# Shift rows turned by VectorE, a fourth bank for exponentials, and the context divided inside the attentions

## The chip, the cores and the metric

The kernel is written in Bass and runs on one core of a Trainium2 chip. The metric is the device time of one execution in microseconds. Engines: TensorE (PE, with PEld for its weight loads), VectorE (DVE), ScalarE (ACT), GpSimd (POOL) and SyncE (SP), which here does nothing but issue DMAs.

## The reference

```python
x = L0_attn_a_x                                    # (8, 512, 256) float32
x = x + attn_a(layernorm(x))                       # 16 heads of 16, causal, two attentions
x = x + ffn(layernorm(x))
x = x + attn_b(layernorm(x))
x = x + ffn(layernorm(x))

def attn_a(x):
    q, k, v = split(x @ Wqkv_w.T + Wqkv_b)
    ctx = causal_attn(q, k, v)                     # softmax(q k^T / 4, masked) v
    conv_out = conv1d(ctx, conv_w, width 3) + conv_b
    ctx2 = causal_attn(conv_out, k, v)
    return ctx2 @ out_w.T + out_b
def attn_b(x):                                     # softmax of exp(-|q - k|^2), 256 wide
    ...
def ffn(x):                                        # eight experts, relu, weighted by how often chosen
    ...
```

## The kernel before, in words

The kernel is a row of blocks, each closed by a barrier of all engines: projection of q, k and v (with a normalisation), attention 1, convolution, attention 2, output projection (with the next normalisation and the gates), the mixture of experts, the distance attention, the mixture again. The change touches attention 1 to the output projection.

An attention (`attention`, L649 on) takes 32 groups: 8 batches x 4 rings, a group being four heads of one batch. q and k stand in a ring of four buffers each. One step i of PE's loop does, unit by unit (ten units of one PSUM bank of 512 columns): the exponentials' scores of group i (`exp_scores`, L880, transposed, with the shift as an extra row), and, interleaved, the maxima's scores of group i + 2 (`max_scores`, L868). Both have a causal mask added by small matmuls (`hide`, L866). Between them stand the weighted sums of group i - 1 (`weigh`, L915). The maxima's scores lie in banks 0 to 2, the exponentials' in banks 3 to 5, unit u in bank u % 3, except that the last unit takes the second bank (`bank_of`, L461). The weighted sums lie in bank 6.

DVE reduces each unit of maxima to block maxima (L804), and these once a step to a shift a row (`shift_down`, L809). PE turns the shift into rows in bank 7 (`turn_shift`, L859, before unit 3), DVE copies them out (`shift_to_rows`, L815), and SP stores them as row 49 of the q buffer (L707). ACT takes the exponentials (L778) and, after nine of them, copies the weighted sums of the group before (L773).

SP has one queue, in this order in step i: wait until the exponentials' scores of group i - 1 are made; load k and q of group i + 3 (L541, four DMAs); store the shift rows of i + 1; load v of i + 1; wait for ACT's copy and store the weighed sums of i - 1 (L716). PE waits at the start of step i for q and k of group i + 2 and for the shift rows of i.

The softmax is divided by its sums afterwards. The row sums of a batch go through DRAM: POOL loads them (L752), DVE inverts them (L838), POOL stores them (L755). `Context.load` (L611) reads the weighed sums of a batch (`ratio`) and the inverses, spread to 16 rows a head, in four DMAs of 256 KB; POOL multiplies them (`multiply`, L635), and DVE or ACT and DVE split the quotient into two parts (`take_hi`, `take_lo`) for PE. Before, this is done for batches 0 and 1 at the end of the attention (`take_early`), and for batches 2 to 7 inside the convolution and the output projection, two batches ahead, with two pairs of buffers. In the projection, POOL also adds the bias to the residual, batch by batch (L1108), and takes the deviation for the normalisation.

## Time and profile before

| what | value |
|---|---|
| median of 3 runs | 1562.03 us (1559.16 to 1564.96) |
| the profiled execution | 1567.17 us |
| its span, first to last instruction | 1565.6 us |
| mean granted clock of TensorE | 0.93 of full |
| busy, share of the span | PE 89%, PEld 66%, DVE 63%, ACT 49%, POOL 13% |
| DVE's block maxima (L804) | 640 x 679 ns |
| ACT's exponentials (L778) | 640 x 597 ns |
| transposing matmuls of the shift (L859) | 64 x 287 ns |
| DVE's copy of the shift rows (L815) | 64 x 278 ns |
| multiplies of POOL (L635) | 32 x 1315 ns |
| bias additions of POOL (L1108) | 8 x 2386 ns |

By stage, in us from the span's start: first maxima at 115.1 and last exponential of attention 1 at about 407; convolution's matmuls from 422.3 to 497.8; attention 2 from 500.8 to 793; projection's matmuls from 805.5; the mixture from about 904.

The page gives, for each engine, the time in which an instruction was running. Matmuls are pipelined, so a busy PE may still be waiting now and then. An idle bracket at a row's end, as `[0.30 <-ACT attn_probs L778]`, says how long the engine sat idle before the row and what released it.

### The profile page before, as it was taken

The page shows a single profiled execution, that of the slowest core. Times are in us where ns is not written, and L with a number is a line of the kernel's source. Part 1 is how long each engine was busy: PE and PEld are TensorE (multiplying, and loading weights), DVE is VectorE, ACT ScalarE, POOL GpSimd, SP SyncE. Part 2 cuts the span into 40 slices and gives each one's busy share as a digit, 9 for nine tenths or more (in the row PEclk, how much of TensorE's full clock was granted, in tenths as well). Part 3 has the DMA queues.
Part 4 walks back from the last instruction along what each step waited for, and adds up shares of the span by engine and source line. Part 5 has one row for each costly group of instructions (what it writes and reads, how often), then busy time and mean ns, then how long its engine had stood idle before and what let it go on. Part 6 is the DMA issues. An engine that isn't in the chain of part 4 may idle for free. (4 is left out here: it accounts for less than half of the span.)

```text
span 1565.6 us, 31549 instructions
## 1 busy us (share of the span) xinstructions
PE 1387.1 (89%) x10596; PEld 1029.5 (66%) x10596; DVE 982.8 (63%) x1895; ACT 766.8 (49%) x1267; POOL 198.2 (13%) x224
## 2 busy tenths in 40 slices
PE   5969999999698999999945779999799999689998
PEld 4756666666376666666534558888587778468886
DVE  5757777778223777777727855565656666454444
ACT  2323767677321566767722235555443443245554
POOL 4100000000121000000026320000122221200000
PEclk9985999999799699999976889999899999789999
DMA  8994676766277466666543100000000000000000
GB/s 285 378 376 118 155 162 152 162 151 139 94 287 253 104 164 153 154 159 153 127 149 109 38 28 1 1 0 1 4 0 1 1 0 1 1 10 19 27 27 27
DMA packets 103077, 163.06 MB, mean 104 GB/s; under 512 B 10784, under 2 KB 53408, under 8 KB 101728
## 3 DMA queue, kind: packets, MB, share of 16 engines
q1 hardware_dynamic: 102112, 161.28, 36.4%
q0 software_dynamic: 896, 0.92, 0.2%
q8 instruction: 36, 0.59, 0.2%
q14 instruction: 33, 0.27, 0.1%
HBM read 94.01 MB, written 67.63 MB: 103 GB/s over the span
## 5 line engine op out<-in xcount | busy, mean ns | idle before, releaser
L778 ACT ACTIVATE attn_probs<-bank 128x512 f32<-128x512 f32 x640 | 347.7, 597 | 213.6 <-PE bank L866 210.8
L804 DVE TENSOR_REDUCE block_max<-bank 128x4 f32<-128x512 f32 x640 | 407.5, 679 | 61.2 <-PE bank L866 60.5
L873 PE MATMUL bank<-k,q 48*128 48x512 f32 (+3 forms) x1024 | 314.9, 401 | 19.5 <-PEq L278 12.9
L886 PE MATMUL bank<-q,k 49*128 49x512 f32 (+3 forms) x1024 | 305.8, 374 | 15.8 <-ACT attn_probs L778 14.6
L1372 PE MATMUL bank<-xt_sb,ffn_w 128*128 128x512 f32 (+1 forms) x1024 | 287.7, 403 | 6.4 <-POOL rounded L1256 6.4
L1278 ACT ACTIVATE spare<-bank,ffn_bias_e,ffn_share 128x512 f32<-128x512 f32 x256 | 199.1, 780 | 190.7 <-PE bank L1372 165.5
L1316 DVE TENSOR_TENSOR spare<-spare 128x512 f32<-128x512 f32 x224 | 154.3, 691 | 176.4 <-ACT spare L1278 176.4
L1372 PEld LDWEIGHTS bank<-xt_sb,ffn_w 128*128 128x128 f32 x1024 | 195.1, 193 | 51.7 <-POOL rounded L1256 6.6
L886 PEld LDWEIGHTS bank<-q,k 49*128 49x128 f32 x1024 | 164.8, 193 | 76.3 <-ACT attn_probs L778 60.7
L866 PE MATMUL bank<-later,pick 64*128 64x128 bf16 (+2 forms) x1280 | 203.6, 244 | 0.0
L866 PE MATMUL bank<-earlier,pick 64*128 64x128 bf16 (+2 forms) x1280 | 196.6, 238 | 0.0
L873 PEld LDWEIGHTS bank<-k,q 48*128 48x128 f32 x1024 | 171.8, 199 | 26.6 <-issue 17.0
L915 PE MATMUL bank<-attn_probs,attn_v 128*32 128x512 f32 (+3 forms) x2048 | 180.3, 449 | 0.7 <-issue 0.7
L1372 PE MATMUL bank<-xt_sb,rounded 128*128 128x512 f32 (+1 forms) x512 | 162.3, 399 | 0.0
L1372 PEld LDWEIGHTS bank<-xt_sb,rounded 128*128 128x128 f32 x512 | 98.1, 192 | 22.0
L866 PEld LDWEIGHTS bank<-later,pick 64*128 64x128 bf16 x1280 | 75.3, 100 | 21.0 <-issue 3.8
L1023 PE MATMUL bank<-rounded 128*128 128x512 f32 x288 | 70.7, 405 | 17.5 <-PEq L701 12.6
L866 PEld LDWEIGHTS bank<-earlier,pick 64*128 64x128 bf16 x1280 | 72.5, 98 | 16.0 <-issue 1.5
L915 PEld LDWEIGHTS bank<-attn_probs,attn_v 128*32 128x32 f32 x2048 | 47.8, 109 | 51.9 <-issue 34.8
L1023 PEld LDWEIGHTS bank<-rounded 128*128 128x128 f32 x288 | 55.2, 194 | 33.0 <-issue 19.7
L1504 ACT ACTIVATE spare<-spare,dist_k_norm 128x512 f32<-128x512 f32 x32 | 23.0, 717 | 91.4 <-DVE spare L1575 91.4
L752 POOL DMA_DIRECT2D attn_sums<-weighed x14 | 7.7, 550 | 435.1 <-DMA weighed<-attn_raw 435.1
(148 smaller groups left out, 1614.5 us busy)
## 6 DMA issues: line engine op xcount, KB each, us to landing
k<-k_parts SPq DMA_DIRECT2D x128, 192.0 KB, 3.6
q<-q_parts SPq DMA_DIRECT2D x128, 192.0 KB, 4.3
attn_v<-v_ones SPq DMA_DIRECT2D x64, 256.0 KB, 3.7
weighed<-attn_raw SPq DMA_DIRECT2D x64, 256.0 KB, 2.0
q_parts<-qkv_out_parts SPq DMA_DIRECT2D x16, 512.0 KB, 5.9
k_parts<-qkv_out_parts SPq DMA_DIRECT2D x16, 512.0 KB, 5.3
v_ones<-qkv_v SPq DMA_DIRECT2D x8, 1024.0 KB, 7.0
spare<-weighed SPq DMA_DIRECT2D x32, 256.0 KB
```

What stands on the lines that cost most here:

```text
L752: pool.dma_start(sums[:, :], sums_of(sh.weighed, turn - 1)).then_inc(s_sums, 16)
L778: act.activation(probs[r % 2][:, u, :], exp_bank[bank_of(u)][:, :], ACT.Exp, scale=SCALE).then_inc(s_exp_read, 1)
L804: dve.tensor_reduce(out, blocks, AX.X, ALU.max).then_inc(s_max_read, 1)
L866: return pe.matmul(out, sh.pick[at:at + TILE, half, :], mask, start=False, stop=last, skip_group_check=True)
L873: pe.matmul(max_bank[bank_of(u)][:, c:c + w], q[r][at:at + ROWS, h, qt * P:(qt + 1) * P], k[r][at:at + ROWS, h, 0:w], start=(c == 0), stop ...
L886: pe.matmul(exp_bank[bank_of(u)][:, c:c + w], k[r][at:at + ROWS + 1, h, kt * P:(kt + 1) * P], q[r][at:at + ROWS + 1, h, kt * P:S], start=( ...
L915: mm = pe.matmul(pv_bank[32 * h:32 * (h + 1), kt * P:S], v[r][:, kt, 32 * h:32 * (h + 1)], probs[r % 2][:, u, c:c + S - kt * P], start=(kt ...
L1023: mm = pe.matmul(out.banks[u][:, :], wp[wi][:, k, at:at + P], c[p][xi][k][:, t:t + S], start=(t == 0 and i == 0 and k == 0), stop=(t == TA ...
L1278: act.activation((acc[p][m] if e == 0 else relu[m])[:, :], unit_bank[(KT * e + m) % 4][:, :], ACT.Relu, scale=share[:, e:e + 1], bias=bias ...
L1316: dve.tensor_tensor(acc[p][m][:, :], acc[p][m][:, :], relu[m][:, :], ALU.add).then_inc(s_acc, 1)
L1372: mm = pe.matmul(unit_bank[u % 4][:, :], wp[wi][:, k, e, m * P:(m + 1) * P], sh.xt[:, xi, k, bass.ds(S * b, S)], start=(i == 0 and k == 0) ...
L1504: act.activation(probs[:, t, :], probs[:, t, :], ACT.Exp, bias=k_norm[p][:, t:t + 1]).then_inc(s_kernel, 1)
```

## The change

It does four things. Shift rows: DVE turns the 128 x 16 shift by four transposes of 32 x 32 into the row buffer, without PE and without a bank; all ten maxima come after it. Banks: bank 7 takes the weighted sums, so the exponentials have banks 3 to 6, used in rotation across groups. Division: `Context.load` is issued by SP in the attentions' own steps 8, 12, ... 28 for batches 0 to 5, and POOL multiplies a step later; the quotients of all batches stay in the `spare` buffer, the inverses have one pair of buffers in the experts' place. Batches 6 and 7 are loaded and multiplied at the head of the convolution and of the projection (`load_rest`, `multiply_rest`). Bias: POOL adds the projection's bias to the residual a row of 256 at a time, one in each step of attention 2.

```diff
+EXP_BANKS = 4
+def exp_bank_of(r, u):
+    return (UNITS * r + u) % EXP_BANKS
...
+    def add_bias(self, pool, i):
+        if self.bias is not None:
+            tokens = self.sh.x[:, bass.ds(i, 1), :]
+            pool.tensor_tensor(tokens, tokens, self.bias_row.unsqueeze(1), ALU.add).then_inc(self.s_biased, 1)
...
-    def load(self, sp, b, p):
-        if not is_early(b):
-            sp.wait_ge(self.s_lo, KT * (b - 1))
+    def load(self, sp, b):
+        sp.wait_ge(self.s_ratio, KT * b + 1)
         for k in range(KT):
...
+    def load_rest(self, sp):
+        sp.dma_start(self.sums, sums_of(self.sh.weighed, B - 1)).then_inc(self.s_sums, 16)
+        self.load(sp, B - 2)
+        sp.wait_ge(self.s_inverse, 1)
+        sp.dma_start(self.sh.inverse[B - 1], self.sums).then_inc(self.s_stored, 16)
+        sp.wait_ge(self.s_stored, 16)
+        self.load(sp, B - 1)
...
+    def multiply_rest(self, pool):
+        for b in range(self.DIVIDED, B):
+            self.multiply(pool, b)
...
-        max_bank, exp_bank, pv_bank = sh.psum[0:3], sh.psum[3:6], sh.psum[6]
-        shift_bank = sh.psum[7]
+        max_bank, exp_bank, pv_bank = sh.psum[0:3], sh.psum[3:3 + EXP_BANKS], sh.psum[7]
...
-                    if isinstance(i, int) and i >= GROUPS - after.EARLY:
-                        b = i - (GROUPS - after.EARLY)
-                        sp.wait_ge(s_inverse_out, 16 * (b + 1))
-                        after.load(sp, b, b)
-                each_group(sp, step, head=1)
+                    if divides(i, r, 0):
+                        sp.wait_ge(s_inverse_out, 16 * (turn - 1))
+                        after.load(sp, turn - 2)
+                each_group(sp, step, *BY_BATCH)
...
+                    after.add_bias(pool, i)
+                    if divides(i, r, 1):
+                        after.multiply(pool, turn - 2)
...
                 def shift_to_rows(i, r):
-                    dve.wait_ge(s_shift_turned, i + 1)
-                    dve.tensor_copy(shift_rows[r % 2][:, :], shift_bank[0:GH * TT, 0:P]).then_inc(s_shift_rows, 1)
+                    dve.wait_ge(s_shift, i + 1)
+                    for a in range(0, P, SQUARE):
+                        ins = dve.transpose(shift_rows[r % 2][:, a:a + SQUARE], shift[r % 2][a:a + SQUARE, :])
+                    ins.then_inc(s_shift_rows, 1)
...
                     if near:
                         shift_down(i + 1, r + 1)
-                    if far:
-                        maxima(i + 2, r + 2, [0, 1])
-                    if near:
                         shift_to_rows(i + 1, r + 1)
                     if far:
-                        maxima(i + 2, r + 2, range(2, UNITS // 2))
+                        maxima(i + 2, r + 2, range(UNITS // 2))
...
-                    pe.transpose(shift_bank[0:GH * TT, 0:P], shift[r % 2][:, :], sh.ident[:, :]).then_inc(s_shift_turned, 1)
...
+                def wait_exp_bank(i, u):
+                    if not (is_first(i) and u < EXP_BANKS):
+                        pe.wait_ge(s_exp_read, UNITS * i + u - EXP_BANKS + 1)
```

Convolution and projection lose their loads, multiplies and bias additions from each batch's step; SP begins with `load_rest`, POOL with `multiply_rest`, and the projection's load of the experts' weights waits until the last multiply.

SP in attention 1's loop, before, from step 1 of a batch to step 2: the store of the weighed sums is followed at once by the loads of k and q, here into ring buffer 1. The turn from step 0 to step 1 reads alike, with the loop's branch between.

```order
L716 DMA weighed<-attn1_raw0 128x512
L728 REGISTER_ALU
L541 ISA
L541 DMA k1<-k_parts 48x1x1024
L541 ISA
L541 DMA k1<-k_parts 48x1x1024
L541 DMA q1<-q_parts 48x1x1024 x2
L706 REGISTER_ALU
L707 DMA q3<-shift_rows1 2x8x128
```

Now, from step 0 of a batch to step 1, the rows right behind that store (L750), from the first of the four loads on (`spare` takes the weighed sums, `experts` the inverses):

```order
L643 DMA spare<-weighed 128x1x512
L645 ISA
L645 DMA experts<-inverse 128x1x512
L643 ISA
L643 DMA spare<-weighed 128x1x512
L645 ISA
L645 DMA experts<-inverse 128x1x512
L763 REGISTER_ALU
L549 ISA
L549 DMA k0<-k_parts 48x1x1024
L549 ISA
L549 DMA k0<-k_parts 48x1x1024
```

Four loads of 256 KB have moved in between the store and k and q of ring buffer 0, once in four steps.

DVE in the attention's beginning, before: the copy from bank 7 stands behind two maxima of the next group.

```order
L804 TENSOR_REDUCE block_max0<-bank1 128x2x2
L809 TENSOR_REDUCE shift0<-block_max0 128x4x2x2
L804 TENSOR_REDUCE block_max1<-bank0 128x4
L804 TENSOR_REDUCE block_max1<-bank1 128x4
L815 CAST shift_rows0<-bank7 16x128
L804 TENSOR_REDUCE block_max1<-bank2 128x4
```

Now the four turns stand right behind the shift, ahead of every maximum.

```order
L841 TENSOR_REDUCE block_max0<-bank2 128x2x2
L841 TENSOR_REDUCE block_max0<-bank1 128x2x2
L846 TENSOR_REDUCE shift0<-block_max0 128x4x2x2
L853 STREAM_TRANSPOSE shift_rows0<-shift0 32x32 x4
L841 TENSOR_REDUCE block_max1<-bank0 128x4
L841 TENSOR_REDUCE block_max1<-bank1 128x4
```

The wait for PE's transpose goes, and a wait of DVE for its own reduce takes its place.

SP at the head of the convolution, before and now: the loads of the last two batches (with the store of the last inverses between) come ahead of the first store of results (L234).

```order
L966 DMA conv_bias<-conv_b 128x2
L620 DMA spare<-weighed 128x1x64
L628 DMA inverse<-spare 128x64
L615 DMA spare<-weighed 128x1x512
L617 DMA spare<-inverse 128x1x512
L615 DMA spare<-weighed 128x1x512
L617 DMA spare<-inverse 128x1x512
L234 DMA q2_parts<-conv_out_parts0 128x2x512
```

```order
L996 DMA conv_bias<-conv_b 128x2
L649 DMA experts<-weighed 128x1x64
L643 DMA spare<-weighed 128x1x512
L645 DMA experts<-inverse 128x1x512
L643 DMA spare<-weighed 128x1x512
L645 DMA experts<-inverse 128x1x512
L652 DMA inverse<-experts 128x64
L643 DMA spare<-weighed 128x1x512
L645 DMA experts<-inverse 128x1x512
L643 DMA spare<-weighed 128x1x512
L645 DMA experts<-inverse 128x1x512
L234 DMA q2_parts<-conv_out_parts0 128x2x512
```

Before, one batch's load stood ahead of the first results; now it is two, and the second waits for a multiply.

## Rows read from the trace of the kernel before

**Rows 1.** Busy time by stage: PE, PEld, DVE, ACT, POOL in us, clock, DMA share, GB/s.
```profile
200.00:300.00 100.00, 97.25 (x1239) 61.45 (x1231) 80.01 (x144) 70.53 (x131) 3.22 (x6) 1.00 0.70 155
...
422.00:500.00 78.00, 70.67 (x288) 55.20 (x288) 19.76 (x29) 17.67 (x28) 15.51 (x12) 0.97 0.71 253
```
**Rows 2.** Timeline of DVE: start, us, line, tiles; the start of each shift.
```profile
204.56 0.22 DVE L809 TENSOR_REDUCE shift<-block_max 128x16 f32<-128x64 f32 x1
...
213.09 0.22 DVE L809 TENSOR_REDUCE shift<-block_max 128x16 f32<-128x64 f32 x1
```
**Rows 3.** Timeline of all engines across the boundary of one step of attention 2.
```profile
613.75 0.47 PE L873 MATMUL bank<-k,q 48*128 48x512 f32 x1
...
614.07 0.69 DVE L804 TENSOR_REDUCE block_max<-bank 128x4 f32<-128x512 f32 x1 [0.28 <-PE bank L866]
...
614.62 0.50 PE L886 MATMUL bank<-q,k 49*128 49x512 f32 x1 [0.30 <-ACT attn_probs L778]
...
614.82 0.50 PE L873 MATMUL bank<-k,q 48*128 48x512 f32 x1
...
616.85 0.28 PE L859 MATMUL bank<-ident,shift 128*16 128x128 f32 x1
...
617.05 0.44 PE L886 MATMUL bank<-q,k 49*128 49x384 f32 x1
...
617.16 0.28 DVE L815 CAST shift_rows<-bank 16x128 fp32r<-16x128 f32 x1 [0.91 <-PE bank L859]
```
**Rows 4.** Timeline of SP in the same step, and landing of the q and k loads.
```profile
614.75 1.40 SPq L541 DMA_DIRECT2D k<-k_parts  x2
...
616.24 1.22 SPq L541 DMA_DIRECT2D q<-q_parts  x2
...
DMA to landing us min/median/max: 3.5/3.6/4.3
```
**Rows 5.** Attention 1's end: first ratio load, first multiply, one microsecond between.
```profile
399.13 0.66 SPq L615 DMA_DIRECT2D spare<-weighed  x1
...
408.91 2.84 POOL L635 TENSOR_TENSOR spare<-spare 128x512 f32<-128x512 f32 x2 [12.73 <-DMA spare<-inverse]
...
403.00:404.00 1.00, 1.00 (x14) 0.47 (x15) 0.00 (x0) 0.86 (x2) 0.00 (x0) 1.00 0.52 180
```
**Rows 6.** Convolution: ratio load, store behind it, ACT's wait; landing of a store without.
```profile
427.88 0.62 SPq L615 DMA_DIRECT2D spare<-weighed  x1
...
430.99 0.46 SPq L236 DMA_DIRECT2D q_parts<-conv_out_parts  x1
...
439.31 0.69 ACT L221 ACTIVATE conv_out_parts<-bank,conv_bias 128x512 fp32r<-128x512 f32 x1 [5.71 <-DMA q_parts<-conv_out_parts]
...
DMA to landing us min/median/max: 3.6/3.6/3.6
```
**Rows 7.** Timeline of the gap after attention 1, and the landing of a store of weighed sums.
```profile
407.29 2.36 PE L915 MATMUL bank<-attn_probs,attn_v 128*32 128x512 f32 x32 [0.33 <-issue]
...
422.29 8.06 PE L1023 MATMUL bank<-rounded 128*128 128x512 f32 x25 [12.64 <-PEq L701]
...
420.53 1.29 DVE L646 TENSOR_TENSOR rounded<-spare,rounded 128x512 fp32r<-128x512 f32 x2
...
weighed<-attn_raw SPq DMA_DIRECT2D x64, 256.0 KB, 2.0
```
**Rows 8.** Busy time and granted clock over most of that gap and the first matmuls.
```profile
413.20:426.60 13.40, 4.31 (x10) 3.47 (x11) 2.82 (x6) 0.00 (x0) 2.70 (x2) 0.50 0.14 45
```
**Rows 9.** Projection: PE's first matmul, DVE's first normalisation; normalisations grouped by line.
```profile
805.53 4.64 PE L1180 MATMUL bank<-rounded 128*128 128x256 f32 x24 [12.59 <-PEq L701]
...
829.47 5.43 DVE L201 TENSOR_SCALAR proj_ln_tokens<-x_res,proj_ln_mv,proj_ln_rstd 128x256 f32<-128x256 f32 x4 [13.20 <-POOL proj_ln_rstd L194]
...
L201 DVE TENSOR_SCALAR proj_ln_tokens<-x_res,proj_ln_mv,proj_ln_rstd 128x256 f32<-128x256 f32 (+1 forms) x32 | 24.2, 817 | 15.5 <-POOL proj_ln_rstd L194 15.5
...
L201 DVE TENSOR_SCALAR ffn_ln_tokens<-x_res,ffn_ln_mv,ffn_ln_rstd 128x256 f32<-128x256 f32 (+1 forms) x32 | 11.0, 409 | 1.5 <-POOL ffn_ln_rstd L194 1.5
```

More of the change, by code:

```diff
@@ L563, in __init__, with ratio @@
         self.c = [[tiles[4 * p + 2 * i:4 * p + 2 * i + KT] for i in range(2)] for p in range(2)]
-        rows = [spare[:, a:a + S] for a in range(0, 8 * S, S)]
-        self.inverse, self.ratio = [rows[0:2], rows[2:4]], [rows[4:6], rows[6:8]]
-        self.sums = spare[:, 8 * S:8 * S + H * S // P]
+        self.spare = spare
+        self.inverse = [experts[:, k, 2:4, :].rearrange("p e d -> p (e d)") for k in range(KT)]
+        self.sums, self.bias = experts[:, 0, 4, 0:H * S // P], experts[:, 1, 4, :]
+    def ratio(self, b, k):
+        return self.spare[:, bass.ds(KT * S * b + S * k, S)]
 class Context:
     EARLY = 2
-    def __init__(self, sh, name, buffers, first, raw):
+    DIVIDED = B - 2
+    def __init__(self, sh, name, buffers, first, raw, bias=None):
         sem = lambda n: sh.semaphore(f"{name}_{n}")
@@ L638, in take_hi @@
     def take_hi(self, copy, eng, b, p):
         for k in range(KT):
-            eng.wait_ge(self.s_ratio, KT * b + k + 1)
-            copy(self.part(0, b, p, k), self.ratio[p][k][:, :]).then_inc(self.s_hi, 1)
+            eng.wait_ge(self.s_ratio, KT * b + k + 2)
+            copy(self.part(0, b, p, k), self.ratio(b, k)).then_inc(self.s_hi, 1)
     def take_lo(self, dve, b, p):
@@ L695, in ends_batch, with divides @@
             return r == after and not (isinstance(i, int) and i < RING)
+        def divides(i, r, after):
+            return r == after and not (isinstance(i, int) and i < 2 * RING)
         def there(i, n):
@@ L925, in _ @@
                 for u in range(UNITS):
-                    if u == TURN_AT:
-                        turn_shift(0, 0)
                     units(None, (1, 1, u))
                 def step(i, r, turn):
-                    far, near, before = there(i, 2), there(i, 1), there(i, -1) and not is_first(i)
+                    far, before = there(i, 2), there(i, -1) and not is_first(i)
                     pr = (r - 1) % RING
@@ L980, in _ @@
             def _(pool):
-                def step(b, p, half, first, last):
-                    if not first and not last:
-                        context.multiply(pool, b + 1, 1 - p, half + p)
-                each_batch(pool, step)
+                context.multiply_rest(pool)
             @block.scalar
@@ L1088, in _ @@
             def _(sp):
[L1089 removed]
                 sp.dma_start(sh.gate_b[:, :], gate_b).then_inc(s_const, 16)
[L1091 to L1092 removed]
+                context.load_rest(sp)
                 sp.wait_ge(s_wlo, 1)
+                sp.wait_ge(context.s_ratio, KT * B + 1)
                 sp.dma_start(sh.experts[:, :, :, :], experts.rearrange("(k p) e n -> p k e n", p=P)).then_inc(sh.s_experts, 16)
[L1096 to L1099 removed]
             @block.gpsimd
             def _(pool):
[L1103 to L1119 removed]
+                context.multiply_rest(pool)
+                for b in range(B):
+                    ln.deviation(pool, b)
             @block.scalar
```

121 lines of the change are left out of this document (44 added, 77 removed).

## The prediction, made before the change was run

> **What bounds the kernel now.** I read the busy time by stage first. In the middle of an attention PE is busy 97.25 of 100 us at a full clock, DVE 80, ACT 71, and the DMA engines 0.70 of the time [rows 1]. Two attentions of 32 steps (one step is one group of four heads) take more than a third of the span, so the length of a step is the number to know: 213.09 - 204.56 = 8.53 us [rows 2]. The reader should see in the merged timeline that PE's small idle time in a step sits at its start [rows 3]. The step starts at 613.75. Unit 1 of the exponentials waits for a bank until 614.62 (0.30 us of PE idle); unit 1 of the maxima starts at 614.82, just after DVE has read, from 614.07 to 614.76, the last unit of the step before, which lies in the same bank. Both chains return at one moment.
>
> The other thing to see is SP's queue. SP waits for ACT's copy of the weighed sums, stores them, and at once starts the loads of q and k for three groups ahead: 614.75, second q load at 616.24 + 0.6 = 616.85, landed at most 4.3 later, 621.2 [rows 4]. PE demands them before the first matmul of the next step, at 613.75 + 8.53 = 622.3. The margin is 1.1 us. Nothing in the busy shares shows this; it decides my forecast.
>
> **The change, part by part.**
>
> *Turning the shifts.* PE loses a transposing matmul a step: 617.05 - 616.85 = 0.20 us [rows 3]. DVE loses a copy of 0.28 and gains four turns of 32x32, which no row shows. Near it, the small reduce takes 0.22 [rows 2] and the copy 0.28 [rows 3]; four at that length in sequence are 0.9 to 1.1, fully overlapped ones could be 0.3 in all. I take 0.6. They are now ahead of the first maximum of the step; DVE has 20 of 100 us idle [rows 1], and the 0.91 wait for PE's transpose goes. I count nothing; if the cover is gone at 1.1 us, unit 5 waits some 0.3 a step, 18 us in all.
>
> *The fourth bank for exponentials.* It removes the wait that ends at 614.62, but the maxima still have three banks and start at 614.82 either way. What is left is the order of the mask matmuls, which I take as 0.08; bounds 0 and 0.36. So a step becomes 8.53 - 0.20 - 0.08 = 8.25, and over 60 steps that is **-17** (bounds -12 and -34).
>
> *Ratio loads in the attentions.* In steps 8, 12, ... 28 of each attention SP now issues four loads (1 MB) after the store of the weighed sums, so ahead of the next step's k and q. Issue alone moves those back: 427.88 to the store behind at about 430.5 is 2.6 us, and 3.3 in a loop with computed addresses (my estimate from 0.62 to 0.66 an issue and 0.2 of registers). Worse is what the loads do to the DMA engines. In attention 1's tail they move alone and the share is 0.52 [rows 5], so about half of the 16 engines carry them; the first is issued at 399.13 and the multiply waits until 408.91, 9.8 us. In the convolution a store of 768 KB behind such a load issued at 427.88 frees its buffer only at 439.31, 11.4 us after; the store issued at 430.99 took 8.3, against 3.6 where no such load was ahead [rows 6]. q and k together are 768 KB as well. With them in the store's place they land at 614.75 + 11.4 = 626.2, and the next step would start at 613.75 + 8.25 = 622.0: PE waits 4.2 us. The lower bound is the issue alone, 616.85 + 3.3 + 4.3 = 624.5, a wait of 2.5; above, 9.8 for the ratio and 3.6 for what is behind it give 13.4, a wait of 6.2. Five such steps in each attention have a q and k load behind them, ten in all: 42 us. The sixth (step 28) has only the shift rows behind it; I take 2.5, twice: 5 us.
>
> The Trainium skill, page "DMA: Bandwidth & Descriptors", section "Why a DMA increments its semaphore by 16 and not by 1", says that a copy runs on the largest number of engines up to 16 that divides both sides' slowest dimension, and names the lowest-numbered ones. Here that is eight heads, thus eight engines, for all four loads; the trace agrees, with its share of 0.52. The section "Queues, rings and completion order" has each engine take its descriptors in ring order. By that rule q and k wait for the slow half, as the store did.
>
> *The clock in those waits.* After attention 1 PE is idle from 407.29 + 2.36 = 409.65 [rows 7], and the granted clock is 0.50 from 413.2 to 426.6 [rows 8], thus 1.2 GHz, 4.3 us of it under unbroken matmuls before it rises. A wait of 4.2 is longer than the 3.5 us after which it had fallen there. If about 4 us of work then runs at half speed, 2 us are lost each time, ten times: **+20** (bounds 0 and 43, the latter with 4.3 us lost). Ratio loads in all: 42 + 5 + 20 = **+67**.
>
> *The gaps after the attentions.* Now DVE splits context 0 and 1 at the end, waiting for GpSimd and its loads until 420.53 + 1.29 = 421.82; PE starts 0.47 later [rows 7]. Afterwards these are divided inside the loop and DVE is done long before. Late next is ACT's last copy (0.6), the store (2.0 to land [rows 7], with 0.3 to start it) and the same 0.47: 409.65 + 3.4 = 413.1, 9.2 earlier. The gap before the projection is as long, 12.59 against 12.64 [rows 9]. Two of them, with 0.1 each of slack: **-19**.
>
> *The convolution.* Its multiplies for batches 2 to 5 are gone, but SP now issues the loads of batches 6 and 7 ahead of the first store of results, and the second waits for GpSimd's multiply of batch 6: 0.8 (sums and start) + 9.8 + 2.84 = 13.4 us after the start. The first store is behind it; its buffer is free at 13.4 + 11.4 = 24.8, where now ACT gets it at 439.31 - 422.29 = 17.0. PE needs what follows from it for batch 2, so it is 7.8 later. Later waits vanish, about 3 of the 78 - 70.67 idle [rows 1]; and 1.2 for the clock: **+6** (bounds -4 and +10).
>
> *The projection.* GpSimd multiplies both last batches before the first normalisation: 13.4 + 9.8 + 2.84 + 1.3 = 27.3 after the start against 829.47 - 805.53 = 23.9, but then four normalisations take 1.6 instead of 5.43 [rows 9]; about even. After it GpSimd has neither multiply nor bias. DVE's normalisations take 817 ns here and 409 in the mixture [rows 9], 0.41 x 28 = 11 us; PE and its round trips take back some: **-9** (bounds -3 and -14).
>
> **The sum.** -17 + 67 - 19 + 6 - 9 = +28 on the profiled execution's own 1567.2 us (span 1565.6): 1595. The median of the runs is 5.1 below that execution, so I forecast 1590.
>
> **Rivals.**
>
> *The loads are hidden (slower turns faster).* q and k land in time, since their rings are not behind the slow half or the step has more slack than I read. For it: the DMA engines are idle 0.30 of the time [rows 1]; against it: the store of 8.3 us [rows 6]. Then -17 - 19 - 9 and -3 for the convolution, whose +6 rests on the same queue: -48, so 1514. It decides if PE's wait per ratio load stays under half a microsecond.
>
> *Only the issue is late.* 2.5 us each, twelve times, 30, no clock lost, convolution +3: -17 + 30 - 19 + 3 - 9 = -12, 1550. For it: 624.5 above is firm; against it again the store.
>
> *The clock stays down for a step.* Half the clock doubles what PE does in a step; if it returns only after a further 5 us than I took, 10 x 3 more are lost: 1620. For it, the slow part after the gap outlasted 4.3 us of work [rows 8]. Against it, each step has full-height matmuls as the convolution has.
>
> *DVE becomes the bound.* Turns of 1.1 us at the head of each step, +18: 1608. DVE's idle fifth [rows 1] speaks against it.
>
> **How the numbers follow.** Forecast 0.43, hidden loads 0.24, only the issue 0.15, clock down 0.12, DVE 0.06. The likeliest one's own range is 1570 to 1612. The range 1514 to 1622 cuts half of the hidden case's spread and the far end of the clock case's, 2 in 10. Within 0.5% (1554 to 1570; about what runs can tell from no change) holds a fifth of the issue case and a little of the forecast: 0.09. Faster: 0.24 and most of 0.15, 0.36. Slower: 0.55.
>
> **What would show it.** In the changed trace: steps of 8.2 to 8.3 us where no ratio load is near; once in four steps one of 12 to 14, with PE waiting for the DMA of q or k at its start and a granted clock of 0.5 behind it; PE without the transposing matmul; a gap of some 3.5 us after each attention; ACT waiting in the convolution until about 25 us after its start; normalisations of 0.4 us. No waits for DMA at step starts would make the forecast wrong; steps under 8.1 would mean that the fourth bank was worth more than I think.

## The result: 1634.7 us, slower, and by more than forecast

The changed kernel takes 1634.65 us (median of 4 runs, 1621.09 to 1658.87) against 1561.78 before; the ratio is 1.0437, 95% interval 1.0349 to 1.0525. The forecast was 1590 with a range of 1514 to 1622. The side was right, the size was not. The profiled execution of the changed kernel is the longest of its four (1658.87 us, with a mean granted clock of 0.878 against 0.893 to 0.901 in the others), and the ratio leaves it out, so the sums below, made on its trace, come out 24 us above the median and charge more to the slow clock than the other three would. Before and after differ in the traces by 1657.3 - 1565.6 = 91.7 us of span.

The stages come first; a stage's PE, PEld, DVE, ACT and POOL times and instruction counts are followed by the granted clock, the DMA share and GB/s. Each row is a stretch from a stage's first matmul to its last, attention 1, convolution, attention 2, projection; the first four are of the kernel before, the next four of the changed one:

```profile
114.00:409.60 295.60, 285.77 (x3360) 180.10 (x3360) 221.19 (x399) 191.08 (x351) 9.03 (x23) 0.93 0.63 150
422.30:497.80 75.50, 70.66 (x288) 55.15 (x288) 19.01 (x28) 16.98 (x27) 15.51 (x12) 0.97 0.71 254
500.80:792.90 292.10, 281.85 (x3360) 178.22 (x3360) 219.23 (x395) 190.97 (x351) 8.26 (x23) 0.95 0.60 146
805.50:886.30 80.80, 49.61 (x291) 44.52 (x292) 59.46 (x126) 17.53 (x30) 43.37 (x34) 0.77 0.31 107
```

```profile
113.90:462.60 348.70, 305.10 (x3328) 183.29 (x3328) 247.28 (x505) 192.90 (x351) 23.20 (x34) 0.82 0.58 141
467.30:546.30 79.00, 70.28 (x288) 56.24 (x288) 19.03 (x28) 16.50 (x27) 5.02 (x4) 0.94 0.55 190
549.30:909.80 360.50, 317.63 (x3328) 189.71 (x3328) 247.35 (x501) 194.04 (x351) 46.15 (x66) 0.79 0.55 133
914.40:980.10 65.70, 42.55 (x291) 37.98 (x292) 43.93 (x126) 16.39 (x30) 13.79 (x18) 0.82 0.19 66
```

Both attentions grew, by 53.1 and 68.4 us; PE has fewer matmuls there (3328 instead of 3360, as the 32 transposing ones are gone) and still more busy time, with a mean clock that fell from 0.93 and 0.95 to 0.82 and 0.79. The convolution grew by 3.5, the projection shrank by 15.1. The gaps between the stages are 8 us shorter each: 467.3 - 462.6 against 422.3 - 409.6, and the same ahead of the projection.

Next, what a steady step does now. The rows are VectorE's, around two consecutive reduces of the shift, as in [rows 2]:

```profile
210.34 0.22 DVE L846 TENSOR_REDUCE shift<-block_max 128x16 f32<-128x64 f32 x1
210.60 0.84 DVE L853 STREAM_TRANSPOSE shift_rows<-shift 32x32 f32<-32x32 f32 x4
218.59 0.22 DVE L846 TENSOR_REDUCE shift<-block_max 128x16 f32<-128x64 f32 x1
```

218.59 - 210.34 = 8.25 us: the step is what was forecast. The four turns take 0.84 where I took 0.6, and hide. What is new stands in the list of waits, whole kernel, TensorE (total, times, longest):

```profile
PE bank L920 <- DMA q<-shift_rows: 47.3, 9, 8.2
PE bank L920 <- DMA q<-q_parts: 27.4, 4, 7.5
```

Here is one of these waits. First SyncE's queue: the store of the weighed sums, the four ratio loads, the loads of k and q, the shift rows. Then TensorE: the first matmul of the step ahead, of the step that waits for q, and of the one behind it (line 920):

```profile
252.45 0.35 SPq L750 DMA_DIRECT2D weighed<-attn_raw  x1
253.18 0.74 SPq L643 DMA_DIRECT2D spare<-weighed  x1
254.13 0.67 SPq L645 DMA_DIRECT2D experts<-inverse  x1
255.05 0.65 SPq L643 DMA_DIRECT2D spare<-weighed  x1
255.90 0.63 SPq L645 DMA_DIRECT2D experts<-inverse  x1
256.82 1.42 SPq L549 DMA_DIRECT2D k<-k_parts  x2
258.33 1.22 SPq L549 DMA_DIRECT2D q<-q_parts  x2
259.66 0.61 SPq L741 DMA_DIRECT2D q<-shift_rows  x1
```

```profile
252.06 0.47 PE L920 MATMUL bank<-q,k 49*128 49x512 f32 x1
...
267.23 0.79 PE L920 MATMUL bank<-q,k 49*128 49x512 f32 x1 [6.73 <-DMA q<-q_parts]
...
278.85 0.47 PE L920 MATMUL bank<-q,k 49*128 49x512 f32 x1
```

Two steps of 8.25 would end at 268.56; they end at 278.85, 10.3 us later. 14.05 us lie between the first ratio load and TensorE's start. The stretches of this event, with the granted clock as the last column but two:

```profile
252.10:260.30 8.20, 8.01 (x108) 4.82 (x104) 7.20 (x16) 5.90 (x12) 0.53 (x1) 1.00 0.50 154
260.40:267.20 6.80, 0.10 (x4) 0.00 (x0) 1.71 (x6) 0.73 (x2) 2.48 (x2) 0.63 1.08 241
267.20:275.70 8.50, 8.47 (x56) 4.72 (x60) 4.40 (x7) 3.58 (x6) 0.00 (x0) 0.50 0.39 95
```

While TensorE waits, the DMA engines are full (1.08); then 8.5 us of work run at 0.50, which is 1.2 GHz, before 2.4 GHz comes back. An event, here and below, is such a wait with the slow work behind it. The ten full events cost, by the same sum over their two steps (three where the clock stayed down longer), 114.7 us: 72.3 in the steps that end in a wait (TensorE sits idle for 70.5 of them, 6.0 to 8.2 at a time) and 42.5 in the slow work behind, 7.2 and 4.2 each.

### The profile page after: what moved, and what is told of

Same layout as the page of the kernel before. It is cut to its first block and busy times, and to the rows that moved or that the text cites. A ratio compares the mean times of both kernels' runs of the same rounds, so it can differ in the third digit from the quotient of the medians.

```text
span 1657.3 us, 31472 instructions
## 1 busy us (share of the span) xinstructions
PE 1433.0 (86%) x10532; PEld 1038.2 (63%) x10532; DVE 1013.3 (61%) x2091; ACT 769.8 (46%) x1267; POOL 200.6 (12%) x248
## 5 line engine op out<-in xcount | busy, mean ns | idle before, releaser
L920 PE MATMUL bank<-q,k 49*128 49x512 f32 (+3 forms) x1024 | 329.8, 409 | 74.9 <-DMA q<-shift_rows 47.3
L907 PE MATMUL bank<-k,q 48*128 48x512 f32 (+3 forms) x1024 | 341.4, 431 | 27.5 <-PEq L278 12.9
L920 PEld LDWEIGHTS bank<-q,k 49*128 49x128 f32 x1024 | 185.1, 217 | 188.2 <-issue 101.8
L907 PEld LDWEIGHTS bank<-k,q 48*128 48x128 f32 x1024 | 187.0, 216 | 49.1 <-DVE block_max L841 29.2
L900 PE MATMUL bank<-later,pick 64*128 64x128 bf16 (+2 forms) x1280 | 217.3, 257 | 0.0
L900 PE MATMUL bank<-earlier,pick 64*128 64x128 bf16 (+2 forms) x1280 | 213.6, 256 | 0.0
L949 PE MATMUL bank<-attn_probs,attn_v 128*32 128x512 f32 (+3 forms) x2048 | 209.8, 512 | 0.0
L900 PEld LDWEIGHTS bank<-later,pick 64*128 64x128 bf16 x1280 | 80.1, 107 | 24.0 <-issue 8.7
L900 PEld LDWEIGHTS bank<-earlier,pick 64*128 64x128 bf16 x1280 | 78.3, 106 | 25.6 <-issue 5.6
L663 POOL TENSOR_TENSOR spare<-spare,experts 128x512 f32 (+1 forms) x32 | 40.1, 1275 | 185.5 <-DMA experts<-inverse 185.5
```

Of the source, the lines that this page charges most:

```text
L663: pool.tensor_tensor(self.ratio(b, k), self.ratio(b, k), self.inverse[k], ALU.mult).then_inc(self.s_ratio, 1)
L900: return pe.matmul(out, sh.pick[at:at + TILE, half, :], mask, start=False, stop=last, skip_group_check=True)
L907: pe.matmul(max_bank[bank_of(u)][:, c:c + w], q[r][at:at + ROWS, h, qt * P:(qt + 1) * P], k[r][at:at + ROWS, h, 0:w], start=(c == 0), stop ...
L920: pe.matmul(exp_bank[exp_bank_of(r, u)][:, c:c + w], k[r][at:at + ROWS + 1, h, kt * P:(kt + 1) * P], q[r][at:at + ROWS + 1, h, kt * P:S], ...
L949: mm = pe.matmul(pv_bank[32 * h:32 * (h + 1), kt * P:S], v[r][:, kt, 32 * h:32 * (h + 1)], probs[r % 2][:, u, c:c + S - kt * P], start=(kt ...
```

## The experiments

The comparisons share the runs of the kernel before (medians 1560.9 to 1565.2). "Wait" is TensorE's idle time ahead of the first matmul of the exponentials' scores (line 920 in the changed kernel) in the step that was read; "way" is the time from the first ratio load's issue to that matmul.

| kernel | us | ratio, 95% interval | wait | way |
|---|---|---|---|---|
| changed kernel | 1634.7 | 1.0437 (1.0349 to 1.0525) | 6.73 | 14.05 |
| turns and bank alone | 1543.2 | 0.9883 (0.9853 to 0.9914) | none | |
| turns alone, three banks | 1545.9 | 0.9890 (0.9863 to 0.9918) | none | |
| ratio loads cut | 1536.7 | 0.9850 (0.9797 to 0.9902) | 1.35 | 8.7 |
| same bytes, all engines | 1568.5 | 1.0044 (1.0026 to 1.0062) | 2.92 | 10.2 |
| GpSimd's queue | 1618.6 | 1.0375 (1.0338 to 1.0412) | 4.47 | 11.4 |
| issued 4 us earlier | 1569.3 | 1.0033 (1.0001 to 1.0064) | 3.31 | 14.4 |
| one load a step | 1513.9 | 0.9668 (0.9641 to 0.9696) | none | |
| the same, stage heads reordered | 1492.8 | 0.9546 (0.9521 to 0.9571) | none | |

Over all its ten events a kernel's waits run from 1.4 to 2.0 us with the loads cut, from 2.4 to 3.6 over all engines and from 2.1 to 3.8 issued earlier; with GpSimd's queue there are twelve, from 4.4 to 6.2.

**The part that is not the division.** The attentions' new code with the division of the kernel before:

> The turned shift rows and the fourth bank alone, in the kernel before: no ratio loads in the attentions, convolution and projection as before. My theory (a step of 8.25 us instead of 8.53, 60 of them, and nothing else): 1562 - 17 = 1545, within 3 us. Rival A, the new turns disturb VectorE or SyncE somewhere outside a steady step: 1550 to 1562. Rival B, the turns are part of what made the changed kernel slow: above 1562. Steps of 8.25 in the trace and no wait for a DMA at a step's start.

Measured 1543.15: the -17 of the prediction stands, and the turns are no part of the loss. A companion kept the three banks:

```
-EXP_BANKS = 4        exp_bank[(UNITS * r + u) % EXP_BANKS]
+EXP_BANKS = 3        exp_bank[bank_of(u)]
```

> The turned shift rows alone, in the kernel before: the exponentials keep the three banks and the order of the kernel before, the bank that the turning left free is unused. My prediction's term for the fourth bank is 0.08 us a step, so steps of 8.33 and 1543 + 5 = 1548. Rival A, the fourth bank is worth nothing beside the maxima's three: 8.25 and 1543. Rival B, it is worth up to 0.28 and the turning nothing: steps of 8.45 to 8.53, 1555 to 1561.

1545.94, and its steps are as long as with four banks. VectorE's shift reduces with three banks:

```profile
231.95 0.22 DVE L820 TENSOR_REDUCE shift<-block_max 128x16 f32<-128x64 f32 x1
240.20 0.22 DVE L820 TENSOR_REDUCE shift<-block_max 128x16 f32<-128x64 f32 x1
```

8.25 again. In a steady step the fourth bank is worth nothing, and all 0.28 come from the turning: a transpose less on TensorE and another order on VectorE, which no run takes apart. That the maxima's three banks set the pace either way is my explanation, not shown. The last three steps of an attention are 1.5 us shorter with four banks (23.4 against 24.9 us in the traces).

**Which part of the ratio loads costs the time.** Four edits of the changed kernel. The first carries 8 rows of 128 (15/16 of the context's rows are left undivided):

```
-sp.dma_start(self.ratio(b, k), groups[:, :, 0].rearrange("g h c t -> (g h) c t"))
+sp.dma_start(self.ratio(b, k)[0:H // KT, :], groups[:, :, 0, 0].rearrange("g h t -> (g h) t"))
-sp.dma_start(self.inverse[k], rows.unsqueeze(1).broadcast_to([H // KT, HD, S]))
+sp.dma_start(self.inverse[k][0:H // KT, :], rows)
```

> The changed kernel with the four ratio loads of each batch at the same place in SyncE's program, each cut to 8 rows of 128, so that nearly nothing is carried; the issue time stays. This leaves out 15/16 of the context's rows in the division inside the attentions. My theory (the loads hold back q and k in the rings of half the engines; issue alone moves q from a landing 0.5 before demand to one 3.0 after it: 258.95 + 4.4 = 263.3 against a demand at 260.3): waits of about 3 instead of 7.0 us, ten times, and with them some of the clock, so 1634.7 - 10 x (4 + 1.5) = 1580, in 1565 to 1595. Rival A, only the issue is late and the transfer costs nothing: unchanged, 1625 to 1650. Rival B, the issue is hidden: no waits at all, 1515 to 1525.

1536.68, between my theory and the rival of a hidden issue. SyncE's rows say why: a cut load is issued in 0.3 us, not in 0.65, so k and q move back by 247.73 - 245.65 = 2.1 us, not by the 3.64 of the changed kernel. The kernel does not hold the issue time fixed, as I had written it would.

```profile
245.65 0.32 SPq L648 DMA_DIRECT2D spare<-weighed  x1
...
247.18 0.28 SPq L650 DMA_DIRECT2D experts<-inverse  x1
247.73 1.40 SPq L549 DMA_DIRECT2D k<-k_parts  x2
```

The second carries the full bytes, from rows that lie in one piece (so it divides the wrong rows by the wrong numbers):

```
+whole = self.sh.weighed[NG * b + 2 * k + n]
+sp.dma_start(dst, whole.rearrange("h n c t -> (h n c) t"))      # n = 0: ratio, n = 1: inverse
```

> The changed kernel with the same bytes at the same place and in the same queue, but each of the four loads taken from 128 rows that lie in one piece in DRAM, which should spread it over all 16 engines. This leaves out the right choice of rows and the broadcast. My theory (half of the engines carry the loads and take 11.3 us for 1 MB): the loads take some 5.6 us, hardly longer than their issue, so waits fall from 7.0 to 3 to 3.5 us and the time to 1575 to 1600, near the kernel with the issue only. Rival A, what counts is the bytes or the memory's rate: waits stay at 7, 1620 to 1650.

1568.51, 6 us below the range that I gave. A stretch behind the first issue, ahead of k and q: 2.6 us of the changed kernel at a DMA share of 0.44, and 1.6 us of this one at 0.80 (last column but one; the end of the store of the weighed sums lies in it, and in the two half microseconds behind that end, 246.5 to 247.5, the share is 0.93 and 0.96):

```profile
254.20:256.80 2.60, 2.60 (x33) 1.44 (x36) 2.58 (x6) 1.58 (x4) 0.53 (x1) 1.00 0.44 121
```

```profile
246.00:247.60 1.60, 1.60 (x18) 0.59 (x17) 1.59 (x5) 1.04 (x2) 0.09 (x1) 1.00 0.80 236
```

Against the cut loads, 1 MB over all engines adds 10.2 - 8.7 = 1.5 us to the way; 1 MB over half of them adds 14.05 - 8.7 = 5.4, 1.6 of it issue. So loads that use half of the engines cost 3.8 - 1.3 = some 2.5 us an event more than loads that use all (the kernel with whole rows issues for 0.2 us longer than the one with cut loads), and the clock on top. This kernel also reads other rows and broadcasts nothing, and no run takes that apart from the number of engines. Both shares agree with the rule that the prediction cites from the Trainium skill's page "DMA: Bandwidth & Descriptors", section "Why a DMA increments its semaphore by 16 and not by 1", that a copy whose slowest dimension is eight heads runs on eight engines.

The third takes the loads out of SyncE's queue:

```
-    sp.wait_ge(s_inverse_out, 16 * (turn - 1)); after.load(sp, turn - 2)
+    pool.wait_ge(s_inverse_out, 16 * (turn - 1)); after.load(pool, turn - 2)
```

> The changed kernel with the ratio loads of the attentions issued by GpSimd into its own queue, everything else the same. My theory (order in SyncE's rings is what holds q and k back): the engines then take turns between two queues, q and k have 48 KB on each of the eight loaded engines and as much of the other queue beside it, 8.3 us at the pace of 128 KB in 11.3, so they land about 1.5 us after demand at most: waits of 0 to 2 us, 1520 to 1560. Rival A, what counts is the sum of bytes on the eight engines, whatever the queue: 1620 to 1650. Rival B, GpSimd's descriptor work for the loads disturbs VectorE: steps with no DMA wait but longer than 8.25.

1618.57, just below rival A's range, and my theory's mechanism falls. SyncE's k and q are no longer behind any ratio load in their queue, nor issued later, and TensorE waits all the same. GpSimd's first and last load, SyncE's k and q beside them, and TensorE's wait:

```profile
231.84 0.61 POOL L650 DMA_DIRECT2D spare<-weighed  x1 [2.62 <-DMA inverse<-attn_sums]
...
233.60 0.60 POOL L652 DMA_DIRECT2D experts<-inverse  x1
```

```profile
231.41 1.52 SPq L549 DMA_DIRECT2D k<-k_parts  x2
233.04 1.23 SPq L549 DMA_DIRECT2D q<-q_parts  x2
```

```profile
243.25 0.74 PE L928 MATMUL bank<-q,k 49*128 49x512 f32 x1 [4.47 <-DMA q<-shift_rows]
```

So the order in SyncE's queue is not needed to delay q and the shift rows. That the two queues share the engines, and that the sum of the bytes on the loaded ones counts, is the account that fits; no trace here names the engine of a load. The wait is lower than 6.73 by 2.3 in the step read, and 5.1 on average against 7.0, no more than the issue that the other queue takes off SyncE (3.64 us) can give.

The fourth leaves queue and bytes alone and issues the loads behind that of v, ahead of the store of the weighed sums:

```
+if divides(i, r, 0):
+    sp.wait_ge(s_inverse_out, 16 * (turn - 1)); after.load(sp, turn - 2)
 if not is_first(i):
     store_weighed(i - 1, r + 1)
-if divides(i, r, 0): ...
```

> The changed kernel with the four ratio loads issued after the load of v, ahead of the wait for the copy of the weighed sums and of its store, thus some 4 us earlier in the same step (about 249.1 instead of 253.18 in the step that was read). My theory as the first runs left it (1.8 MB lies on engines of which eight carry two thirds, 14.0 us from the first issue to the landing of q, plus a part of the issue time): landing at 249.1 + 14.0 = 263.1 against a demand at 260.3, waits of 2 to 3 us instead of 7.0, the light case in step 28 gone, 1550 to 1575. Rival A, only SyncE's issue ahead of k and q counted for the difference (1.6 us, as the run with cut loads showed): waits of 5 to 5.5, 1590 to 1610. Rival B, waits vanish: 1517 to 1525.

1569.3, as my theory had it. The way is unchanged (14.4 us), and the demand comes 3.4 us later on it:

```profile
241.60 0.73 SPq L643 DMA_DIRECT2D spare<-weighed  x1
...
256.01 0.49 PE L920 MATMUL bank<-q,k 49*128 49x512 f32 x1 [3.31 <-DMA q<-shift_rows]
```

**What brings the clock down.** 15 matmuls ahead of the wait, in the steps behind ratio loads:

```
+if r == 2 and not (isinstance(i, int) and i < 2 * RING):
+    wait_exp_bank(i, 0)
+    for _ in range(FILL):
+        pe.matmul(exp_bank[exp_bank_of(r, 0)][:, :], q[r][0:ROWS, 0, 0:P], k[r][0:ROWS, 0, :], start=True, stop=True)
 pe.wait_ge(s_shifted[r], 16 * (turn + 1))
```

> The changed kernel, with 15 matmuls of 128 x 512 put ahead of TensorE's wait for q and the shift rows in each of the 12 steps behind ratio loads (some 6.5 us, written to a bank that the step overwrites; they compute nothing that is used). The loads stay as they are. Question: is the clock's part of an event separate from the wait. My theory (of 11.5 us an event 6.7 is the wait and 4.7 the half clock behind it, which falls because TensorE sits idle): the waits are filled, the clock stays at full, each event costs 7 to 7.5, so 1634.7 - 10 x 4.5 - 2 x (8 - 6.5) = 1587, in 1575 to 1597; the spread between runs shrinks. Rival A, the clock falls for another reason than idleness (the DMA load, or power): unchanged or longer, 1630 to 1650. Rival B, the filler delays the loads' demand chain further: above 1650.

1628.46 (ratio 1.041, 1.037 to 1.045), 1.5 below rival A's range and outside my theory's. The 15 took 3.72 us, not 6.5, and 2.5 to 4.9 us of idle time were left in the ten events, with the clock down as before. At the two light waits (step 28's loads, with 1.84 and 2.25 us of idle time in the changed kernel) the 15 left no idle time, and there the clock stayed at 1.00, where it falls in the changed kernel. So 29 of them:

> As the run with 15 filling matmuls, with 29 of them. The 15 took only 3.72 us, and TensorE still sat idle for 3.3 to 4.9 us behind them, so the clock fell as before: they were too few, at 0.25 us each. 29 take some 7.1 us, as long as the wait. My theory (the half clock behind a wait comes from the idle time, not from the loads): step starts without idle time, granted clock 1.00 behind them, each event costs 7.1 to 7.5 instead of 11.5: 1634.7 - 10 x 4.2 = 1593, in 1583 to 1600. Rival A, the clock falls for another reason (the loads' own traffic, or power): half clock behind the wait all the same, 1625 to 1645. Rival B, the waits grow with the filler since the requests for data behind it start later: 1600 to 1620 at full clock.

1669.47 (1.0685, 1.0653 to 1.0716), against every theory that I had. There is no idle time at any event, and at each of the twelve the clock falls in the midst of the filler, as in the second row here:

```profile
260.30:264.30 4.00, 4.00 (x23) 3.24 (x18) 1.78 (x7) 0.83 (x2) 0.14 (x1) 1.00 0.88 217
264.90:269.10 4.20, 4.20 (x16) 3.08 (x14) 0.00 (x0) 0.00 (x0) 1.77 (x2) 0.50 0.92 260
```

Two runs tell the kind of work from the loads' traffic: the same filler 128 rows high (`k[r][:, 0, 0:P], k[r][:, 0, :]` in place of `q[r][0:ROWS, 0, 0:P], k[r][0:ROWS, 0, :]`), and the filler of 48 rows with the loads cut.

> As the run with 29 filling matmuls, each now 128 rows high instead of 48 (same bank, same count, nothing of it is used). In the run before TensorE had no idle time at the events, and the granted clock still fell to 0.50, 4.6 us after the last steady work, in the middle of the filler. Theory A (what TensorE does counts, not only that it is busy: matmuls of 48 rows alone do not hold the clock): the clock stays at 1.00 through the events, each costs 7.1 to 7.5, 1593 to 1605. Theory B (the traffic of the ratio loads, which begins at the same time, takes the clock down, whatever TensorE does): half clock at the same places, 1655 to 1680.

> The run in which the ratio loads are cut to 8 rows (15/16 of the context's rows are left out of the division), with the same 29 filling matmuls of 48 rows. Theory A: the clock falls in the filler as before, without any traffic behind it; 12 events of 7.1 and some 4 for the clock on 1514: 1514 + 12 x 7.1 + 10 x 4.5 = 1644, in 1630 to 1660. Theory B (the loads' traffic): full clock throughout, 1514 + 12 x 7.1 = 1599, in 1590 to 1608.

1593.44 (1.0179, 1.0148 to 1.0209) and 1665.1 (1.0635, 1.0606 to 1.0663), the latter 5 above Theory A's range. With full height the clock holds at all twelve events, under the whole traffic of the loads (share 0.99), in the filler and behind it:

```profile
258.81 6.91 PE L972 MATMUL bank<-k 128*128 128x512 f32 x29
```

```profile
258.80:265.70 6.90, 6.90 (x35) 5.42 (x31) 1.71 (x6) 0.72 (x2) 2.53 (x2) 1.00 0.99 239
265.70:273.30 7.60, 7.60 (x107) 4.59 (x106) 6.12 (x10) 5.12 (x10) 0.57 (x1) 1.00 0.41 104
```

With 48 rows it falls at all twelve events though the ratio loads are cut:

```profile
265.20:268.30 3.10, 3.10 (x14) 2.23 (x12) 0.00 (x0) 0.00 (x0) 0.00 (x0) 0.50 1.01 174
```

This row is no stretch without traffic: other transfers keep the DMA engines full (1.01). The run shows only that the ratio loads are not needed for the fall. That full traffic does not bring the clock down is shown by the filler of full height, and that a TensorE that is busy in the records does not hold it up by that alone by the two of 48 rows. The filler of full height also takes its weights from k instead of q, and no run takes this apart from the height. The run of 1593 is also a price of the clock: with the same loads and the waits filled it is some 40 us faster (1.0179 against 1.0437 of the kernel before), over all twelve events, though the filler makes each light one some 5 us longer.

**A version without the waits.** One of the four loads in each step, behind that of v, and GpSimd's multiply a step after the fourth:

```
-if divides(i, r, 0):
-    sp.wait_ge(s_inverse_out, 16 * (turn - 1)); after.load(sp, turn - 2)
+if not (isinstance(i, int) and i < 2 * RING):
+    after.load_piece(sp, turn - 2, r)          # ahead of store_weighed; r = 0..3: ratio 0, inverse 0, ratio 1, inverse 1
```

> The changed kernel with one of the four ratio loads in each step, after the load of v, GpSimd's multiply one step after the fourth; nothing else is moved. My theory: 256 KB on eight engines is 11.3 / 4 = 2.8 us and lands before q and k are issued, 3.5 us later, so no step start waits, and the full clock stays: from the run with the turns alone, 1543 - 7.5 - 7.2 for the gaps, + 4 for the convolution, - 18 for the projection = 1515, in 1510 to 1520. Rival A, each of the 24 pieces of an attention pushes SyncE's store or the next q by 0.3 to 0.6 us: 1525 to 1545. Rival B, GpSimd or the engines' sum still makes waits once a batch: above 1550.

1513.9, ratio 0.9668 (0.9641 to 0.9696), as my theory had it. SyncE's queue around a piece; it is issued into 2.7 us in which the queue was waiting:

```profile
253.87 0.73 SPq L644 DMA_DIRECT2D spare<-weighed  x1
256.55 0.35 SPq L769 DMA_DIRECT2D weighed<-attn_raw  x1
257.17 1.45 SPq L550 DMA_DIRECT2D k<-k_parts  x2
```

On top of it, the heads of the two stages: the last batch's loads behind the stores of batch 0 in the convolution; deviation 0, multiply 6, deviation 1, multiply 7 in the projection.

```
-                context.multiply_rest(pool)
-                for b in range(B):
-                    ln.deviation(pool, b)
+                for b in range(B):
+                    ln.deviation(pool, b)
+                    if b < B - context.DIVIDED:
+                        context.multiply(pool, context.DIVIDED + b)
```

> As the kernel with one load a step, and the heads of the two stages put in another order: in the convolution SyncE loads the last batch behind the stores of batch 0; in the projection GpSimd makes the first deviation ahead of its multiplies (deviation 0, multiply 6, deviation 1, multiply 7). My theory: the 20.1 us in which TensorE waits for the normalised tokens of batch 0 in the projection shrink to some 4, and the convolution gets back 2 to 4: 1515 - 16 - 3 = 1496, in 1490 to 1505. Rival A, TensorE next waits for something as late (the multiply of batch 6 or the experts' load): 1505 to 1515. Rival B, VectorE becomes the projection's bound (47.7 of 69.6 us busy now): a gain of some 10, 1500 to 1508.

1492.75, ratio 0.9546 (0.9521 to 0.9571), the fastest. Convolution and projection are now:

```profile
398.90:467.60 68.70, 68.64 (x288) 55.35 (x288) 19.03 (x28) 16.50 (x27) 5.09 (x4) 0.98 0.60 218
758.30:810.90 52.60, 44.85 (x291) 40.67 (x292) 46.11 (x126) 16.25 (x30) 13.90 (x18) 0.88 0.24 82
```

The convolution gained 11 (79.9 to 68.7 us), more than the 3 expected; TensorE is now busy for all of it. In the projection the longest wait for normalised tokens fell from 18.2 to 4.4 us.

**Why the projection gained more than forecast.** The bias back on GpSimd there, on the kernel with one load a step:

```
                context.multiply_rest(pool)
+               add_bias(0)                    # tokens of batch b: x[:, TT * b:TT * (b + 1), :]
                for b in range(B):
+                   if b: ln.deviation(pool, b - 1)
+                   if b < B - 1: add_bias(b + 1)
+               ln.deviation(pool, B - 1)
```

> As the kernel with one load a step (1513.9), but the projection's bias is added by GpSimd in the projection, four groups of a batch at once as in the kernel before, not inside the second attention. My prediction gave the projection -9 from VectorE's normalisations, which fall from 817 to about 410 ns when GpSimd has neither multiplies nor bias beside them; measured was -15. My theory: most of what was gained hangs on the bias (8 additions of some 2.4 us or more stand beside normalisations in every batch): 1513.9 + 8 to 12 = 1524. Rival A, it is the multiplies of batches 2 to 5 that cost: 1514 to 1517. Rival B, the bias inside the attention costs there and the kernel gets faster with it back: below 1512.

1532.99 (0.9804, 0.9771 to 0.9836), 19 more, where I had expected 8 to 12. But I had put the first addition behind both last multiplies, so a second run had it ahead of them, as in the kernel before:

> As the run with the bias back in the projection, with the bias of batch 0 ahead of GpSimd's last multiplies, where the kernel before has it (the run before had it behind them, so VectorE's first addition waited until 15 us later than it had to). In that run a batch took 8.4 us against 6.7 without the bias. My theory: the head comes back, the slower batches stay: 1533 - 7 = 1526 (range 1521 to 1530), thus 12 us for the bias beside VectorE. Rival A, the head was all of it: 1514 to 1518. Rival B, the head costs nothing since the first normalisation waits for the multiplies anyway: 1531 to 1535.

1526.77 (0.9770, 0.9734 to 0.9807): 12.9 us for the bias by the medians, 16 by the ratios. The groups of the normalisations and of the additions in the projection, with the bias there and without it (instructions, busy us, mean ns, idle us ahead of them):

```profile
L201 DVE TENSOR_SCALAR proj_ln_tokens<-x_res,proj_ln_mv,proj_ln_rstd 128x256 f32 (+1 forms) x28 | 19.5, 756 | 0.6 <-POOL proj_ln_rstd L194 0.6
L1186 DVE TENSOR_TENSOR x_res<-bank,x_res 128x512 f32<-128x512 f32 (+1 forms) x16 | 10.9, 684 | 20.0 <-POOL x_res L1145 19.4 <-PE bank L1214 0.5
```

```profile
L201 DVE TENSOR_SCALAR proj_ln_tokens<-x_res,proj_ln_mv,proj_ln_rstd 128x256 f32 (+1 forms) x25 | 8.7, 410 | 16.5 <-POOL proj_ln_rstd L194 16.5
```

The normalisations are slower with the additions of 2.4 us there (756 against 410 ns), and VectorE's sum waits for GpSimd's addition, 19.4 us in all. But that wait belongs to this run's order, which has the bias of batch 1 behind both multiplies; the kernel before adds it ahead of them, and its sums hardly wait. Here are its groups, from TensorE's first to its last matmul of the projection's own sums, and the changed kernel's normalisations in the same stretch:

```profile
L201 DVE TENSOR_SCALAR proj_ln_tokens<-x_res,proj_ln_mv,proj_ln_rstd 128x256 f32 (+1 forms) x24 | 21.4, 952 | 15.3 <-POOL proj_ln_rstd L194 15.3
L1152 DVE TENSOR_TENSOR x_res<-bank,x_res 128x512 f32 (+1 forms) x15 | 10.2, 684 | 1.9 <-PE bank L1180 1.8
```

```profile
L201 DVE TENSOR_SCALAR proj_ln_tokens<-x_res,proj_ln_mv,proj_ln_rstd 128x256 f32 (+1 forms) x24 | 8.2, 407 | 18.4 <-POOL proj_ln_rstd L194 18.4
```

The normalisations alone are 13.2 us shorter there, and a split of the gates' weights 1.6 (2.0 to 0.4), together 14.8 of the 15.1 that the stage is shorter.

## Why the prediction was wrong in size, step by step

**The steady step** was right: 8.25, -16.8 over 60. That the sum fits is partly luck: the turning gave all 0.28, of which I had expected 0.20, and the bank nothing (experiment with three banks).

**The wait behind the ratio loads, 4.2 us each,** is the first term that failed: 7.0 us of idle time on average (6.73 in the step that was read), thus 70 us instead of 42. I had taken the convolution's 11.4 us from the first ratio load to the freed buffer [rows 6] for the way of k and q, as both are 768 KB behind the same four loads. The way is 14.05. The two differ in their issue: the store is two DMAs, whose issue ends at 430.99 + 0.46, 3.6 us after the first ratio load [rows 6]; k and q are four, whose issue ends at 258.33 + 1.22, 6.4 us after it. These 2.8 us are as much as the way was short by, 2.6; that the one is the cause of the other is argued, not shown. The bound that I had written, 9.8 + 3.6 = 13.4 [rows 5, 6], was the better reading, and the wait that I drew from it, 6.2, the nearest. The mechanism as I told it, order in the ring, was not needed: in another queue waits of 4.4 to 6.2 remain.

**The clock, 2 us each,** is the second: 4.2 in the profiled execution, thus 42.5 us instead of 20, just my upper bound of 43 for ten. I had given the half clock 4 us of work; in the event above it lasted 8.5. The comparison with the filler of full height, by ratios over several executions, gives some 40 us for ten full and two light events together, so more than 20 as well. The rival "the clock stays down for a step" (0.12) came nearest, together with the longer wait. My picture that idle time alone lets the clock fall was also incomplete, as the fillers of 48 rows show.

**The two light waits, 5 us,** are the third: some 19, the last three steps of each attention against those before. The wait itself was 1.84 and 2.25, near the 2.5 that I took, but the clock fell there too: the step behind it ran at a mean clock of 0.60, and the last one at 0.50. I had charged no clock for it.

**What is left of the gap:** attention 2 also began 4.5 us slower, at half clock for two steps. That need not be the change's doing: the turns alone have such a start in attention 1, and the kernel with one load a step in attention 2. Sum of the profiled execution: waits and clock 72.3 + 42.5 + 19 + 4.5 = 138, -16.8 for the steps, -16 for the two gaps (forecast -19), +3.5 for the convolution (+6), -15 for the projection (-9), -2.3 in the rest: +91.7. A gap is 4.7 us long, not 3.5: TensorE starts 3.9 us after the last store's issue (463.38 to 467.26), for which I had 0.3 + 2.0 + 0.47.

**The convolution's wait** came as worked out, to half a microsecond, though the stage grew by 3.5 and not by 6. ACT's eviction of batch 1 starts 491.56 - 467.3 = 24.3 us after the start (forecast 24.8), behind the store:

```profile
491.56 0.69 ACT L221 ACTIVATE conv_out_parts<-bank,conv_bias 128x512 fp32r<-128x512 f32 x1 [13.58 <-DMA q_parts<-conv_out_parts]
```

**The projection:** normalisations fell to 407 ns as forecast. I had counted them from a mean of 817 ns over all 32; the 24 in the stretch that decides stood at 952. And I had given 2 us back for TensorE and its round trips, of which nothing is seen.

## What to carry to other kernels

When transfers are added ahead of a demand, take the whole time from the first added issue to the landing of what stands behind them, with every issue and all bytes on the engines that carry them, and compare it with the time until the demand. Moving the added loads to another queue helped little here (1618.6 for 1634.7 us); one load a step, in a stretch in which the queue was waiting, took the waits away. Price a wait of TensorE together with the slow work behind it: here waits of some 7 us cost 11.5 in the profiled execution. A row that is taken for another because its bytes are the same should be compared in its number of DMAs too.

## What the runs showed of the hardware that I had not expected

- The granted clock fell to 0.50 under unbroken matmuls of 48 rows (128 x 512 out, 29 in a row), with the ratio loads and without them, and stayed at 1.00 under the same number 128 rows high with the DMA engines 0.99 busy. Matmuls of 48 and 49 rows are also about half of TensorE's busy time in a steady step, whose clock is 1.00; there mask matmuls of 64 rows and weighing ones of 128 stand among them. What exactly decides was not isolated.
- Even short waits can lose the clock, and length alone does not tell which: with the loads cut, waits of 1.79, 1.51 and 1.76 us in attention 1 were followed by a step with a mean clock of 0.69, those of 1.35 and 1.69 by one at 1.00; in attention 2 one of 1.68 was followed by 0.69, and those of 1.98, 1.77, 1.57 and 1.45 by 1.00.
- A load of 8 rows is issued in 0.3 us, one of 128 rows from eight heads in 0.65, one of 128 rows in one piece in 0.35: the price of an issue depends on its shape.
- Four turns of 32 x 32 on VectorE take 0.84 us.
